# Aggregation in float32r with values in two parts, first and last group in two pieces, and new instruction orders

**Trace summary.** The page is one execution under the profiler, slowest core; times in us unless marked ns, Lnnn a source line. Parts: engine busy times, 40 slices in busy tenths (PEclk is TensorE's granted clock), DMA queues, the critical chain, the costliest instruction groups (busy, mean ns, idle before and its releaser), DMA issues.

```text
span 157.9 us, 3443 instructions
## 1 busy us (share of the span) xinstructions
PE 141.9 (90%) x941; PEld 120.2 (76%) x941; DVE 118.6 (75%) x544; ACT 106.5 (67%) x285; POOL 92.7 (59%) x175
## 2 busy tenths in 40 slices
PE   6459979999999999999999999999999999999420
PEld 2147858896989898989898989898889879777320
DVE  0487697999998999697969798998977736844420
ACT  0446535565876979696878687877786957778540
POOL 7306067675977496938583848585768661773030
PEclk9965999999999999999999999999999999999997
DMA  3899220233023242424242422222022020202223
GB/s 97 228 254 291 63 66 4 66 101 102 19 86 108 62 130 70 133 66 135 69 137 67 133 66 73 66 66 66 0 73 69 2 66 4 66 0 66 66 71 87
DMA packets 26986, 13.41 MB, mean 85 GB/s; under 512 B 1360, under 2 KB 26960, under 8 KB 26960
## 3 DMA queue, kind: packets, MB, share of 16 engines
q1 hardware_dynamic: 25968, 12.65, 28.1%
q10 hardware_dynamic: 992, 0.46, 1.1%
HBM read 8.91 MB, written 4.19 MB: 83 GB/s over the span
## 4 chain that ended last, share of the span: by engine, by line
PE 77%; ACT 8%; DMA 4%; DVE 4%; issue 2%; ACTq 2%; DVEq 0%
PE b_hg L960 17%; PE b_e L991 8%; PE b_hg L982 8%; PE b_turn L927 8%; PE b_agg L968 8%; PE b_pv L1000 8%; PE b_v L975 7%; PE b_hg L959 4%; DMA K_w<-in_L_gnn_K_w 4%; PE b_v L927 4%; ACT p L475 3%; ACT att L427 2%; PE b_e L989 2%; DVE bn L665 1%; ACT pT L468 1%
## 5 line engine op out<-in xcount | busy, mean ns | idle before, releaser
L342 POOL TENSOR_TENSOR pool_of_tiles<-att,pool_of_tiles 128x512 f32<-128x512 f32 x15 | 19.1, 1276 | 27.1 <-ACT att L427 27.1
L960 PE MATMUL b_hg<-w_hg,pool_of_tiles 128*128 128x256 f32 x128 | 34.1, 390 | 0.0
L665 DVE BATCH_NORM_STATS2 bn<-pool_of_tiles 128x6 f32<-128x128 f32 x128 | 27.7, 278 | 4.1 <-DMA pool_of_tiles<-in_x 3.7
L335 POOL TENSOR_SCALAR pool_of_tiles<-pool_of_tiles,neg_mean,rstd 128x128 f32<-128x128 f32 x64 | 28.5, 459 | 1.6
L960 PEld LDWEIGHTS b_hg<-w_hg,pool_of_tiles 128*128 128x128 f32 x128 | 25.3, 198 | 5.2 <-issue 0.5
L475 ACT ACTIVATE p<-logits,neg_max 128x128 f32<-128x128 f32 x64 | 20.4, 391 | 5.1 <-DVE neg_max L731 5.0
L482 ACT ACTIVATE th<-b_hg 128x512 f32<-128x512 f32 x16 | 9.6, 597 | 17.7 <-PE b_hg L960 17.7
L968 PEld LDWEIGHTS b_agg<-vals,onehot 128*128 128x128 f32 x128 | 16.3, 192 | 4.7 <-issue 4.7
L683 DVE TENSOR_SCALAR pool_of_tiles<-pool_of_tiles,mv,rstd 128x128 f32<-128x128 f32 x64 | 19.6, 371 | 0.3 <-POOL rstd L319 0.2
L427 ACT ACTIVATE att<-b_pv,rinv 128x128 f32<-128x128 f32 x64 | 18.0, 361 | 1.6 <-DVE rinv L737 1.5
L690 DVE SCALAR_TENSOR_TENSOR vals<-th,b_hg 128x512 f32<-128x512 f32 x16 | 11.0, 686 | 10.4 <-ACT th L482 10.4
(11 more groups left out here) (100 smaller groups left out, 241.7 us busy)
## 6 DMA issues: line engine op xcount, KB each, us to landing
adj<-in_adj SPq DMA_DIRECT2D x16, 256.0 KB, 2.9
pool_of_tiles<-in_x SPq DMA_DIRECT2D x15, 256.0 KB, 2.9
out<-pool_of_tiles SPq DMA_DIRECT2D x15, 256.0 KB, 2.7
out<-pool_of_tiles SPq DMA_DIRECT2D x2, 128.0 KB, 3.4
pool_of_tiles<-in_x ACTq DMA_DIRECT2D x1, 128.0 KB, 2.9
pool_of_tiles<-in_x SPq DMA_DIRECT2D x1, 128.0 KB, 2.7
W_loop<-in_L_gnn_W_loop SPq DMA_DIRECT2D x1, 64.0 KB, 3.6
rows<-in_L_gnn_b_loop ACTq DMA_DIRECT2D x1, 64.0 KB, 3.8
```

The costliest lines, as they stand in the source:

```text
L335: ins = pool.tensor_scalar(graph(xn1[r], b), graph(x1[g % Y_RING], b), neg_mean[r][:, b:b + 1], rstd[1][r][:, b:b + 1], ALU.add, ALU.mult)
L342: pool.tensor_tensor(x1[r][:, :], att[g % 2][:, :], x1[r][:, :], ALU.add).then_inc(S["y"], 1)
L665: ins = nc.vector.bn_stats(bn[k][r][:, b, :], graph(tile, b))
L960: ins = nc.tensor.matmul(hg_view[:, b, :], graph(h0T[g % 2], b), w_hg[:, :], start=False, stop=b % 2 == 1)
```

**Timings so far.**

| What | Value |
| --- | --- |
| Median of 3 runs | 158.14 us (157.79 to 159.4) |
| Time of the profiled execution | 159.64 us, its span 157.9 us |
| Mean granted TensorE clock | 0.972 of full speed |
| TensorE busy | 141.9 us, 90% of the span |
| TensorE weight load | 120.2 us, 76% |
| VectorE busy | 118.6 us, 75% |
| ScalarE busy | 106.5 us, 67% |
| GpSimd busy | 92.7 us, 59% |
| TensorE in the chain that ended last | 77% of the span |

**Task.**

```python
h = relu(layernorm(x))
hl = h @ W_loop.T
vals = (hl + b_loop) * sigmoid(hl @ Wg_loop.T + bg_loop)
x = x + relu(einsum('bnm,bmd->bnd', (adj_t == 1), vals))
h = relu(layernorm(x))
f = h @ W_w.T + W_b
q = f @ Q_w.T + Q_b
k = f @ K_w.T + K_b
e = leaky_relu(einsum('bnd,bmd->bnm', q, k) / sqrt(128), 0.2)
e = where(adj == 0, -1e9, e)
x = x + relu(softmax(e, axis=2) @ f)
```

**Modification.** The one-hot tile and two new tiles, `vals_high` and `vals_low`, are float32r. ScalarE copies `vals` to `vals_high`, which rounds it, and GpSimd subtracts that from `vals` to get `vals_low`. TensorE makes eight float32r products a group in place of four in float32. The steps of group 15's attention layer are cut in two halves of two graphs, the second in another PSUM bank, and its second norm goes from GpSimd to VectorE; group 0's first steps are cut in the same way. The bias rows are loaded as single rows and brought to their place by small products, and the rows of the gate bias to three partitions in place of 128. The order of the steps on every engine is new. The path that is not taken becomes a loop (not shown).

```diff
-        vals = [sb(f"vals{r}", [128, W]) for r in two]
-        onehot = [sb(f"onehot{r}", [128, W]) for r in two]
+        vals = [sb(f"vals{r}", [128, W]) for r in two]
+        vals_high = [sb(f"vals_high{r}", [128, W], F32R) for r in two]
+        vals_low = [sb(f"vals_low{r}", [128, W], F32R) for r in two]
+        onehot = [sb(f"onehot{r}", [128, W], F32R) for r in two]
...
+        def rest_of_values(pool, S, g):
+            r = g % 2
+            pool.wait_ge(S["vals_high"], g + 1)
+            wait(pool, S["agg"], g - 1)
+            pool.tensor_tensor(vals_low[r][:, :], vals[r][:, :], vals_high[r][:, :], ALU.subtract).then_inc(S["vals_low"], 1)
...
+        def round_values(act, S, g):
+            r = g % 2
...
+            act.wait_ge(S["vals"], g + 1)
+            wait(act, S["agg"], g - 1)
+            nc.scalar.activation(vals_high[r][:, :], vals[r][:, :], ACT.Copy).then_inc(S["vals_high"], 1)
...
+        def aggregate(r):
+            for b in range(PER):
+                nc.tensor.matmul(graph(b_agg, b), graph(onehot[r], b), graph(vals_high[r], b), start=True, stop=False)
+                ins = nc.tensor.matmul(graph(b_agg, b), graph(onehot[r], b), graph(vals_low[r], b), start=False, stop=True)
+            return ins
...
         def relational(pe, S, g):
             pe.wait_ge(S["onehot"], g + 1)
-            pe.wait_ge(S["vals"], g + 1)
+            pe.wait_ge(S["vals_low"], g + 1)
             wait(pe, S["x1"], g)
-            for b in range(PER):
-                ins = nc.tensor.matmul(graph(b_agg, b), graph(onehot[g % 2], b), graph(vals[g % 2], b), start=True, stop=True)
-            ins.then_inc(S["agg"], 1)
+            aggregate(g % 2).then_inc(S["agg"], 1)
...
         def load_gate_rows(engine):
-            engine.dma_start(rows[:, 0:D], t["L0_gnn_b_loop"].to_broadcast([128, D])).then_inc(rows_in, 16)
-            engine.dma_start(rows[:, D:2 * D], t["L0_gnn_bg_loop"].to_broadcast([128, D])).then_inc(rows_in, 16)
+            engine.wait_ge(rows_zeroed, 1)
+            engine.dma_start(rows[0:96:32, 0:D], t["L0_gnn_b_loop"].to_broadcast([3, D])).then_inc(rows_in, 16)
+            engine.dma_start(rows[0:96:32, D:2 * D], t["L0_gnn_bg_loop"].to_broadcast([3, D])).then_inc(rows_in, 16)
...
-        def scores(pe, S, g):
+        def scores(pe, S, g, half=None):
             pe.wait_ge(S["masked"], g + 1)
             wait(pe, S["logits"], PER * g)
-            pe.wait_ge(S["vT"], g + 1)
-            nc.tensor.matmul(b_e[:, :], masker[:, :], masked[g % 2][:, :], start=True, stop=False)
-            for b in range(PER):
-                ins = nc.tensor.matmul(graph(b_e, b), graph(vT[g % 2], b), graph(h1T[g % 2], b), start=False,
-                                       stop=b == PER - 1)
+            pe.wait_ge(S["vT"], counted_to(g, half))
+            c = columns_of(half)
+            e = b_agg if half == 1 else b_e
+            nc.tensor.matmul(e[:, c], masker[:, :], masked[g % 2][:, c], start=True, stop=False)
+            for b in graphs_of(half):
+                ins = nc.tensor.matmul(graph(e, b), graph(vT[g % 2], b), graph(h1T[g % 2], b), start=False,
+                                       stop=b == graphs_of(half)[-1])
             ins.then_inc(S["scores"], 1)
...
             weighted(pe, S, 13)
-            hw_product(pe, S, 15, after=16)
-            v_product(pe, S, 15, after=16)
-            turn_p(pe, S, 14, after=16)
...
-            scores(pe, S, 15)
+            v_product(pe, S, 15, half=0, vT=15)
+            v_product(pe, S, 15, half=1)
+            hw_product(pe, S, 15, half=0, hwS=15)
+            hw_product(pe, S, 15, half=1, hwS=15)
+            scores(pe, S, 15, half=0)
+            turn_p(pe, S, 14, h1T=16)
+            scores(pe, S, 15, half=1)
             weighted(pe, S, 14)
```

More of the change, by code:

```diff
@@ L7 @@
 BF16 = mybir.dt.bfloat16
+F32R = mybir.dt.float32r
 I32 = mybir.dt.int32
@@ L25 @@
 Y_RING = 8
+LAST = GROUPS - 1
 ONES = D
@@ L46, in semaphores, with counted_to, graphs_of, columns_of @@
     return S
+def counted_to(g, half):
+    return g + 1 + (half if g == LAST and half is not None else 0)
+def graphs_of(half):
+    return range(PER) if half is None else range(half * PER // 2, (half + 1) * PER // 2)
+def columns_of(half):
+    return slice(0, W) if half is None else slice(half * W // 2, (half + 1) * W // 2)
 def wait(engine, sem, value):
@@ L220, in store, with store_last @@
             sp.dma_start(out_dram[g], by_graph(x1[r])).then_inc(S["y_out"][r], 16)
[L222 to L228, removed]
+        def store_last(sp, S, half):
+            r = LAST % Y_RING
+            two_graphs = slice(half * PER // 2, (half + 1) * PER // 2)
+            sp.wait_ge(S["y_half"], half + 1)
+            sp.dma_start(out_dram[LAST][:, two_graphs, :], by_graph(x1[r])[:, two_graphs, :]).then_inc(S["y_out"][r], 16)
         def all_stored(sp, S):
@@ L470, in exponentials @@
-        def exponentials(act, S, g):
+            c = columns_of(half)
+            source = b_agg if half == 1 else b_turn
+            nc.scalar.activation(pT[g % 2][:, c], source[:, c], ACT.Copy).then_inc(S["pT"], 1)
+        def exponentials(act, S, g, half=None):
             r = g % 2
             wait(act, S["p_turned"], g - 1)
-            for b in range(PER):
+            for b in graphs_of(half):
                 act.wait_ge(S["logits"], PER * g + b + 1)
@@ L477, in exponentials, with gate_tanh @@
             ins.then_inc(S["p"], 1)
-        def gate_tanh(act, S, g):
-            act.wait_ge(S["hg"], g + 1)
+        def gate_tanh(act, S, g, half=None):
+            first = g == 0 and half == 0
+            two = slice(graphs_of(half)[0], graphs_of(half)[-1] + 1)
+            act.wait_ge(S["hg_first" if first else "hg"], g + 1)
             wait(act, S["vals"], g - 1)
-            nc.scalar.activation(by_graph(th[g % 2]), hg_view[:, :, D:2 * D], ACT.Tanh, scale=0.5).then_inc(S["tanh"], 1)
@@ L484, in fold_gates, with fold_gate_weights @@
-        def fold_gates(act):
+            nc.scalar.activation(by_graph(th[g % 2])[:, two, :], hg_view[:, two, D:2 * D], ACT.Tanh, scale=0.5)\
+                .then_inc(S["tanh_first" if first else "tanh"], 1)
+        def fold_gate_weights(act):
             act.wait_ge(turned, 1)
             nc.scalar.activation(WgT[:, :], b_e[:, D:2 * D], ACT.Copy).then_inc(gates_folded, 1)
-            nc.scalar.activation(w_hg[:, 0:D], b_e[:, 0:D], ACT.Copy, scale=0.5)
-            act.wait_ge(turned, 2)
+            nc.scalar.activation(w_hg[:, 0:D], b_e[:, 0:D], ACT.Copy, scale=0.5).then_inc(gates_folded, 1)
@@ L613, in scalar_program @@
+            relu_second(act, S, 10)
+            relu_first(act, S, 14)
+            exponentials(act, S, 9)
+            one_hot(act, S, 13)
+            mask(act, S, 10)
+            pT_to_sbuf(act, S, 9)
             v_to_sbuf(act, S, 10)
-            exponentials(act, S, 9)
             attention(act, S, 8)
+            gate_tanh(act, S, 13)
+            mask(act, S, 11)
+            relu_first(act, S, 15)
             relu_second(act, S, 11)
-            one_hot(act, S, 14, exact=not first)
@@ L676, in first_statistics, with first_norm, second_norm_last, gated_values @@
             statistics(dve, S, g, 0, x[g % X_RING])
-        def first_norm(dve, S, g):
+        def first_norm(dve, S, g, half=None):
             r = g % 2
+            first = g == 0 and half == 0
             dve.wait_ge(S["rstd0"], g + 1)
             wait(dve, S["h0_turned"], g - 1)
-            for b in range(PER):
+            for b in graphs_of(half):
                 ins = nc.vector.tensor_scalar(graph(xn0[r], b), graph(x[g % X_RING], b), mv[0][r][:, b, 0:1],
                                               rstd[0][r][:, b:b + 1], ALU.subtract, ALU.mult)
-            ins.then_inc(S["xn0"], 1)
-        def gated_values(dve, S, g):
-            dve.wait_ge(S["tanh"], g + 1)
-            wait(dve, S["agg"], g - 1)
-            nc.vector.scalar_tensor_tensor(by_graph(vals[g % 2]), by_graph(th[g % 2]), 1.0, hg_view[:, :, 0:D],
-                                           ALU.add, ALU.mult).then_inc(S["vals"], 1)
-        def residual(dve, S, g, more):
+            ins.then_inc(S["xn0_first" if first else "xn0"], 1)
+        def second_norm_last(dve, S, half):
+            g = LAST
+            r = g % 2
+            dve.wait_ge(S["rstd1"], g + 1)
+            wait(dve, S["h1_turned"], g - 1)
+            for b in graphs_of(half):
+                ins = nc.vector.tensor_scalar(graph(xn1[r], b), graph(x1[g % Y_RING], b), mv[1][r][:, b, 0:1],
+                                              rstd[1][r][:, b:b + 1], ALU.subtract, ALU.mult)
+            ins.then_inc(S["xn1_last"], 1)
+        def gated_values(dve, S, g, half=None):
+            first = g == 0 and half == 0
+            two = slice(graphs_of(half)[0], graphs_of(half)[-1] + 1)
+            dve.wait_ge(S["tanh_first" if first else "tanh"], g + 1)
+            wait(dve, S["vals_low"], g - 1)
```

(177 more changed lines are left out.)

995 lines of the change are left out of this document (573 added, 422 removed).

**Estimate beforehand.** The prediction took TensorE to bound the middle and a chain of dependent steps the end: 158.1 - 5 (aggregation) - 1.2 (end) - 0.6 (start) = 151.3 us, range 147.5 to 158.5.

**Effect.** The kernel now needs 0.75% more time.

The changed kernel takes 159.93 us (median of 20 runs, 158.4 to 161.28), the kernel before 158.44 us (20 runs, 157.5 to 159.4). The ratio is 1.0075 with a 95% interval of 1.0043 to 1.0107: slower by 0.8%, where I forecast 151.3 us.

The account below looks back on a forecast made before the run.

Parts of the forecast that it names:

- TensorE sets the pace in the middle: Middle of the run: TensorE is busy for all of 24.34 us over three groups, 8.11 us a group; other engines have less work.
- eight float32r products would cost 0.44 us and free 0.45 us a group: Aggregation on TensorE: about 0.055 us a product against 0.89 us a group before; 7.2 us over 16 groups, 5 kept.
- at an even price the time would be about 156.3 us: Aggregation: if float32r products came at half the float32 price, no gain there and about 156.3 us; no chance of its own.
- the attention layer of the last group in two halves takes 1.2 us off: End of the kernel: the second piece of the last group overlaps the first's next step, about 1.2 us off.
- the forecast of the end: End of the kernel: a chain of dependent steps, which splitting the last group in two pieces shortens by about 1.2 us.
- the start gains 0.6 us: Start of the kernel: smaller loads and a split first group take an estimated 0.6 us off.
- part of the gain would be lost to waits on fuller engines: Middle groups: with TensorE, VectorE, ScalarE and GpSimd over 90% full, waits leave 5 of the 7.2 us gain.

**Why the prediction was wrong.**

**The main cause: the new products are bound by their weight loads, so no work was taken off TensorE, and the end lost in a collision what it had won.** The aggregation of a group took 0.89 us of TensorE before and as much after, where I had counted on 0.44. Going back to float32 within the changed kernel gave 159.9 us against 159.93. Moving two GpSimd additions ahead of another GpSimd step, with nothing else changed, gave 157.14 us: 2.8 us less by the medians. In ratios, 0.9936 over 1.0075 is 0.986, or 2.2 us.

**That TensorE sets the pace in the middle** held: it is busy for 40.00 of the 40 us from 80 to 120 us in both kernels, with 282 instructions in both.

**That eight float32r products would cost 0.44 us and free 0.45 us a group** was the step that failed, and it carried 5 us of the 6.8 forecast. I priced a product by its moving columns alone, with the rate of a bfloat16 product of 512 columns. That rate was nearly right where it binds: a float32r product of 512 columns took 0.24 us. But those of 64 and 128 columns took 0.11 us each and those of 256 columns 0.12. What I left out is that each product loads its own 128 weight columns, and for float32r this takes 0.11 us, twice what 128 columns need to stream. With 64 weight columns eight products took 0.48 us in place of 0.85, and in bfloat16 with 128 weight columns 0.46. Four float32 products are issued as eight instructions, which also load weights eight times and took 0.11 us each, so the exchange was even. The hint was in the profile of before: the weight load was busy 7.17 of 8.11 us a group.

In float32 the moving columns alone would cost as much as the load: in the kernel before, an instruction with 128 moving columns took 0.11 us, one with 256 took 0.22 (four in 0.86 us) and one with 512 took 0.43. At 256 columns float32r, at 0.12 us, is thus ahead of float32, and at 128 it isn't. In the changed kernel the two products of a graph also load the same one-hot tile twice in a row; whether one load could serve both was not tested.

The Trainium skill, "TensorE: Matmul & The Clock Gate", section "LDWEIGHTS (loading the stationary operand)", gives a load as the number of columns over 1.2 in ns, which makes an estimate of 107 ns for 128 and 53 ns for 64, and says that the columns count, not the rows. The runs agree: 0.11 us with 128, and no more than 0.06 with 64. The Trainium skill, in the section "Weight-path perf modes — Fast Weight Load (FWL) and DoubleRow" of "TensorE: Matmul & The Clock Gate", says that the fast load is on for 128 weight columns unless the type is FP32; the bfloat16 products at 0.06 us agree, and those in float32r at 0.11 behave as FP32 does in that sentence.

**That at an even price the time would be about 156.3 us** was in the forecast as a case of its own, and the aggregation is that case; the time still came out 3.6 us above it. Of these, 2.2 to 2.8 us are the collision, 0.6 us the gain at the start that did not come, and 0.3 us that the kernel before has a median of 158.44 us and not the 158.1 that I started from.

**That the attention layer of the last group in two halves takes 1.2 us off** was about right: in one piece again it cost 1.1 us (about 0.3 to 1.9). It also closes the account: 158.44 less 1.1 is 157.3 us, and the kernel with the additions earlier took 157.14.

**What the forecast of the end left out** is the collision. The order puts two small VectorE operations, part of the flag that says whether `adj` holds other values than 0 and 1, beside two GpSimd additions, and they took 1.24 and 1.18 us in place of 0.16 and 0.17. TensorE's list has the turning of the flag ahead of the products for the last groups, so it stood 2.16 us; then the granted clock of the stretch from 140 to 148 us was 0.79, and one set of eight products took 1.71 us in the chain against 0.89 elsewhere. With the additions earlier the clock of that stretch was 1.00. The fall of the clock does not follow each time: four traces have the collision and a stand of 2.16 to 2.18 us, and behind it the clock of that stretch was 0.79 and 0.81 in two (the changed kernel, and the same with 16 products of several widths added) and 1.00 in the other two (the kernel with its aggregation back in float32, and the changed one with 32 products of several weight widths added). How much of the 2.2 us is the wait and how much the clock is not known.

The Trainium skill, "GPSIMD Engine Reference", section "Specifications", says that GpSimd shares its SBUF interfaces with VectorE, with contention for VectorE instructions with two SBUF inputs or in a 2-port perf mode. The trace agrees for the first operation, which has two SBUF inputs. The second has one, and whether it ran in a 2-port mode the trace doesn't show. It is not alone: one norm of 128 x 128 elements, with one SBUF input too, took 1.30 us at 95.4 us in the changed kernel where the others took 0.34, beside GpSimd's subtraction; TensorE had no gap there, so it cost nothing. And the first operation took only 0.14 us beside a GpSimd power on 128 x 4 elements, so not every GpSimd instruction does this.

**That the start gains 0.6 us** failed by the traces; no run tested it. The smaller loads did come sooner: TensorE began the products of the score weights at 7.58 us against 9.91. But VectorE's new order has the first statistics behind the work on the gate bias rows, at 7.58 us where before they began at 3.69, so that its first norm began at 10.6 us against 9.3 and TensorE stood for 2.35 us until 11.24 us. The first gate product of group 0 starts at 13.64 us in the chain against 13.25 before. A product for the bias that the kernel before didn't have takes 0.41 us of TensorE at 18.3 us, and near 41 us TensorE waits 0.86 us in the chain for a tile that ScalarE moves, where before it had no gap from 40 to 80 us. These three add up to 1.7 us, and the last aggregation ends at 135.97 us against 134.20, 1.8 us later. From there to the end the changed kernel took 22.5 us against 23.7 before, and 19.4 us with the additions earlier (135.4 to 154.8). 1.8 less 1.2 is the 0.6 us between the two spans. These are single executions, whose times lie up to 1.2 us off the medians, so the sizes are rough.

**That part of the gain would be lost to waits on fuller engines** found no support: 8 us less work on ScalarE and 20 us less on GpSimd changed nothing that can be seen, 159.9 us against 159.93 with the collision, and 157.69 against 157.14 without it. As the new products freed no time on TensorE, the case that I had in mind, four engines over 90% full, did not arise.

**Left open:** in the traces, the kernel before needs 4.4 us from its last addition to the end of the span, the one with the additions earlier 2.3 us. The issue of each of the last two stores took 1.25 to 1.27 us before and 0.37 to 0.39 us in the changed kernel. Part of the shorter end is this; the traces don't show why, and there is one trace of the kernel before, of an execution 1.2 us above its median.

**What to carry to other kernels.**

Price a TensorE product by the larger of two times, its weight load and its moving columns; a cheaper rate for the moving side brings nothing where the weight load is the larger, and splitting the moving operand in two doubles the products and with them the loads. Where one list has a small VectorE step on SBUF tiles that other engines wait for, look at what GpSimd does in the same microsecond; it matters only where such a wait reaches TensorE's list. When a sum of small gains ends in nothing, compare the duration of the same small instruction in both traces before looking at the large ones.

**What the runs showed of the hardware.**

- A float32r product with 128 weight columns took 0.11 us at 64 and 128 moving columns, 0.12 at 256 and 0.24 at 512. I had expected 0.055 us at 128. A float32 product is two instructions of 0.11 us at 128 moving columns, 0.22 at 256 and 0.43 at 512.
- With 64 or 32 weight columns and 128 moving columns a float32r product took 0.06 us, as a bfloat16 product with 128 of both did.
- A VectorE addition on 128 x 16 elements took 0.14 to 0.16 us with no GpSimd addition beside it and 1.24 us beside one of 128 x 512; an operation with one SBUF input took 0.17 and 1.18 us. Beside a GpSimd power on 128 x 4 elements the addition took 0.14 us.
- After TensorE had stood 2.16 us, its granted clock fell to the lower of its two levels, 1.2 of 2.4 GHz: it was 0.50 from 144 to 146 us, though TensorE was busy for all of that window. The products of the scores took 1.71 us there and 0.89 us elsewhere. After a stand of 2.18 us in the kernel with the float32 aggregation it stayed at 1.00.
